# A megakernel of two attention layers and two expert layers: band projections with the tokens normalised by ScalarE, the value bias folded into the output bias, the values split from PSUM, the transposes moved among the products, and the loads in another order

## The diff under test

ScalarE normalises the tokens, as scale times token plus shift, two chunks ahead; GpSimd makes the shift (minus mean times reciprocal root) with two more small operations per chunk. The values get no bias: each softmax row sums to one, so `bv` enters through `bv @ Wo.T`, made once by a float32 product and added to the output bias. ScalarE then takes the values' high halves straight from PSUM, and VectorE the low ones, also from PSUM, in place of GpSimd. TensorE transposes the next chunk after the query and key products and ahead of the value products. The tables `cos` and `sin` move from ScalarE's queue to the sync queue and are split by chunk; tokens and tables are ordered by first use and waited for one by one.

```diff
...
-        self.bob = sb("bob", [P, D])
+        self.bob, self.bv, self.bvB = sb("bob", [P, D]), sb("bv", [P, 1]), sb("bvB", [P, P])
...
@@ -138,10 +140,29 @@
...
         sp.dma_start(self.bob[:], io["bo"].rearrange("(a n) -> a n", a=1).broadcast_to([P, D])).then_inc(self.loaded, 16)
+        sp.dma_start(self.bv[:], io["bvA"]).then_inc(self.loaded, 16)
...
+    LOADED = 8 * 16
...
+    def widen(self, nc, act):
+
+        act.wait_ge(self.loaded, self.LOADED)
+        act.wait_ge(self.cleared, 1)
+        nc.scalar.activation(self.bvB[:], self.bvB[:], ACT.Identity, bias=self.bv[:], scale=0.0).then_inc(self.widened, 1)
...
+    def bias_product(self, nc, pe, bank):
+
+        pe.wait_ge(self.widened, 1)
+        nc.tensor.matmul(bank, self.bvB[:], self.wo32[:], start=True, stop=True).then_inc(self.multiplied, 1)
...
+    def set_bias(self, nc, dve, bank):
+
+        dve.wait_ge(self.multiplied, 1)
+        nc.vector.tensor_tensor(self.bob[:], self.bob[:], bank, ALU.add).then_inc(self.biased, 1)
...
-        pool.wait_ge(self.loaded, 7 * 16)
+        pool.wait_ge(self.loaded, self.LOADED)
...
-                for a, b, loaded in ((0, 2, x_first), (2, NCH // 2, x_loaded), (NCH // 2, NCH, x_loaded)):
+                def load_x(a, b, loaded):
                     sp.dma_start(X[:, a * TPC:b * TPC, :], xt[:, a * TPC:b * TPC, :]).then_inc(loaded, 16)
+
+                def load_tables(h):
+                    cols = slice(h * CH, (h + 1) * CH)
+                    sp.dma_start(cos[:, :, cols], io["cos"][:, :, cols]).then_inc(tables[h], 16)
+                    sp.dma_start(sin[:, :, cols], io["sin"][:, :, cols]).then_inc(tables[h], 16)
+
+                load_x(0, 2, x_first)
+                load_tables(0)
+                load_x(2, 4, x_next[0])
+                load_tables(1)
+                load_x(4, NCH, x_next[1])
                 late.load(sp, io)
                 late.copy_masks(sp)
                 stack(sp, (0, STACKED_FIRST), Q4, K4, qk, qk_hi, qk_lo, stacked, batch_stacked)
...
-                pool.sem_inc(v_lo, 1)
...
-                pool.wait_ge(zeroed, 2)
+                nc.gpsimd.memset(late.bvB[:], 0.0).then_inc(late.cleared, 1)
+                pool.wait_ge(zeroed, 3)
...
@@ -230,6 +264,10 @@
                     nc.gpsimd.tensor_tensor(vare[:, h], mv[:, h, :, 1], epsc[:], ALU.add).then_inc(eps_added, 1)
                     pool.wait_ge(eps_added, c + 1)
                     nc.gpsimd.tensor_tensor(rstd[:, h], vare[:, h], halfneg[:], ALU.pow).then_inc(rstd_ready, 1)
+                    nc.gpsimd.tensor_tensor(shift[:, h], mv[:, h, :, 0], minus[:], ALU.mult).then_inc(shift_part, 1)
+                    pool.wait_ge(rstd_ready, c + 1)
+                    pool.wait_ge(shift_part, c + 1)
+                    nc.gpsimd.tensor_tensor(shift[:, h], shift[:, h], rstd[:, h], ALU.mult).then_inc(shift_ready, 1)
...
-                    pool.wait_ge(v_hi, c + 1)
-                    nc.gpsimd.tensor_tensor(
-                        V[:, ds(c * 8, 8), 1, :, 0:DA], v32[:].rearrange("p w (h d) -> p w h d", d=DA),
-                        V[:, ds(c * 8, 8), 0, :, 0:DA], ALU.subtract).then_inc(v_lo, 1)
...
-                act.dma_start(bias[:], io["biasA"]).then_inc(const_loaded, 16)
-                act.dma_start(bvb[:], io["bv"].rearrange("(a n) -> a n", a=1).broadcast_to([P, D])).then_inc(const_loaded, 16)
-                act.dma_start(cos[:], io["cos"]).then_inc(const_loaded, 16)
-                act.dma_start(sin[:], io["sin"]).then_inc(const_loaded, 16)
-                act.wait_ge(weights_loaded, 32)
+                act.dma_start(bias[:], io["biasA"]).then_inc(weights_loaded, 16)
+                act.wait_ge(weights_loaded, 48)
                 nc.scalar.activation(whi[:], w32[:], ACT.Copy).then_inc(weights_hi, 1)
+
+                def normalise(c, h):
+                    act.wait_ge(shift_ready, c + 1)
+                    act.wait_ge(xhat_transposed, c)
+                    for j in range(TPC):
+                        ins = nc.scalar.activation(xh[:, j, :], X[:, TPC * c + j, :], ACT.Identity,
+                                                   bias=shift[:, h, j:j + 1], scale=rstd[:, h, j:j + 1])
+                    ins.then_inc(xhat_ready, 1)
...
-                def chunk(b, h, last=False):
+                def chunk(b, h, more=True):
                     c = chunks_of_batch * b + h
-                    if not last:
+                    if more or h == 0:
                         xT_high(b + h, 1 - h)
                     for n, name in enumerate("qk"):
                         act.wait_ge(rotated, 2 * c + n + 1)
                         nc.scalar.activation(qk[name, "h"][:, ds(c * CH, CH)], rot[:, n, :], ACT.Copy).then_inc(qk_hi, 1)
-                    act.wait_ge(v_biased, 1 + c + 1)
-                    nc.scalar.activation(V[:, ds(c * 8, 8), 0, :, 0:DA], v32[:].rearrange("p w (h d) -> p w h d", d=DA),
-                                         ACT.Copy).then_inc(v_hi, 1)
-
+                        if n == 0:
+                            act.wait_ge(v_done, 1 + c + 1)
+                            nc.scalar.activation(V[:, ds(c * 8, 8), 0, :, 0:DA], psV[:].rearrange("p w (h d) -> p w h d", d=DA),
+                                                 ACT.Copy).then_inc(v_hi, 1)
+                            if more:
+                                normalise(c + 2, h)
+                            elif h == 0:
+                                late.widen(nc, act)
+
+                normalise(0, 0)
                 xT_high(0, 0)
+                normalise(1, 1)
                 with act.Fori(0, B - 1) as b:
                     for h in range(chunks_of_batch):
                         chunk(b, h)
-                chunk(B - 1, 0)
-                chunk(B - 1, 1, last=True)
+                for h in range(chunks_of_batch):
+                    chunk(B - 1, h, more=False)

...
-                dve.sem_inc(v_biased, 1)
+                dve.sem_inc(v_lo, 1)
...
-                def normalise(c, h):
-                    dve.wait_ge(rstd_ready, c + 1)
-                    dve.wait_ge(xhat_transposed, c)
-                    for j in range(TPC):
-                        ins = nc.vector.tensor_scalar(xh[:, j, :], X[:, TPC * c + j, :], mv[:, h, j, 0:1],
-                                                      rstd[:, h, j:j + 1], ALU.subtract, ALU.mult)
-                    ins.then_inc(xhat_ready, 1)
...
-                    if more or h == 0:
-                        normalise(c + 1, 1 - h)
...
-                    dve.wait_ge(v_done, 1 + c + 1)
-                    dve.wait_ge(v_lo, 1 + c)
-                    nc.vector.tensor_tensor(v32[:], psV[:], bvb[:, None, :].broadcast_to([P, 8, D]),
-                                            ALU.add).then_inc(v_biased, 1)
+                    if not more and h == 1:
+                        late.set_bias(nc, dve, psX[:, 0:P])
+                    dve.wait_ge(v_hi, c + 1)
+                    nc.vector.tensor_tensor(
+                        V[:, ds(c * 8, 8), 1, :, 0:DA], psV[:].rearrange("p w (h d) -> p w h d", d=DA),
+                        V[:, ds(c * 8, 8), 0, :, 0:DA], ALU.subtract).then_inc(v_lo, 1)

                 dve.wait_ge(x_first, 16)
                 stats_of(0, 0)
                 stats_of(1, 1)
-                normalise(0, 0)
                 dve.wait_ge(weights_hi, 1)
                 nc.vector.tensor_tensor(wlo[:], w32[:], whi[:], ALU.subtract).then_inc(weights_lo, 1)
-                dve.wait_ge(const_loaded, 64)
-                dve.wait_ge(x_loaded, 2 * 16)
                 xT_low(0, 0)
-                with dve.Fori(0, B - 1) as b:
+                dve.wait_ge(x_next[0], 16)
+                for h in range(chunks_of_batch):
+                    dve.wait_ge(tables[h], 32)
+                    chunk(0, h, True)
+                dve.wait_ge(x_next[1], 16)
...
-                    pe.wait_ge(v_biased, 1 + c)
+                    if last:
+                        late.bias_product(nc, pe, psX[:, 0:P])
+                    else:
+                        transposes(c + 1)
+                    pe.wait_ge(v_lo, 1 + c)
...
-                    if not last:
-                        transposes(c + 1)
-
-                pe.wait_ge(weights_loaded, 32)
+
+                pe.wait_ge(weights_loaded, 48)
+                pe.wait_ge(zeroed, 5)
+                transposes(0)
                 pe.wait_ge(weights_lo, 1)
-                pe.wait_ge(zeroed, 4)
-                transposes(0)
...
-        "bv": f["L0_attn_a_bv"],
+        "bvA": c(f["L0_attn_a_bv"][:, None]),
...
```

More of the change, by code:

```diff
@@ L128, in __init__ @@
         self.wo32, self.woh, self.wol = sb("wo32", [P, D]), sb("woh", [P, D], F16), sb("wol", [P, D], F16)
-        self.bob = sb("bob", [P, D])
+        self.bob, self.bv, self.bvB = sb("bob", [P, D]), sb("bv", [P, 1]), sb("bvB", [P, P])
         self.loaded, self.prepared, self.masked = st.sem("late_loaded"), st.sem("late_prepared"), st.sem("late_masked")
```

(24 more changed lines are left out.)

## The program it belongs to

```python
x = hidden_state                                  # (4, 1024, 128)
h = (x - mean(x)) / sqrt(var(x) + 1e-5)           # per token, no gain
q, k, v = rope(h @ Wq.T + bq), rope(h @ Wk.T + bk), h @ Wv.T + bv
scores = q k^T / sqrt(8), over the own block of 64 and the one before, masked to a band
x = x + (softmax(scores) @ v) @ Wo.T + bo
...
x = x + experts(layernorm(x))
x = x + full_attention(layernorm(x))
x = x + experts(layernorm(x))
```

## Where the time went without the edit

| | us |
|---|---|
| median of 3 runs | 1717.37 |
| lowest, highest | 1709.72, 1717.58 |
| the profiled execution's own time | 1718.13 |
| its span in the trace | 1716.3 |
| DVE (VectorE) busy | 1314.7 (77%) |
| PE (TensorE) busy | 1364.8 (80%) |
| ACT (ScalarE) busy | 995.5 (58%) |
| POOL (GpSimd) busy | 1124.2 (65%) |
| mean granted clock of TensorE, share of full | 0.912 |

### Its profile

One profiled execution on the slowest core, in us unless ns is written; L12 is line 12 of the kernel. 1 busy time (PEld: TensorE's weight loads), 2 busy tenths in 40 slices (PEclk: granted clock), 3 DMA queues, 4 the chain that ended last, 5 costly groups with the idle time before them and its releaser, 6 DMA issues. The chain is left out here.

```text
span 1716.3 us, 35553 instructions
## 1 busy us (share of the span) xinstructions
PE 1364.8 (80%) x11891; PEld 754.5 (44%) x11891; DVE 1314.7 (77%) x2610; ACT 995.5 (58%) x2256; POOL 1124.2 (65%) x873
## 2 busy tenths in 40 slices
PE   4558888642699924799999999999999989579991
PEld 2346666541689822122223322233222222369991
DVE  6979999775478737577777997888987888667783
ACT  1359999641577712355555666556655665367771
POOL 5567777464771554377777888788888787181755
PEclk9889999955899965799999999999999999789996
DMA  5326000024898811111110011101110111258992
GB/s 148 86 64 208 0 0 0 3 101 124 267 296 264 274 56 36 25 25 25 25 25 16 23 25 26 27 18 28 29 31 19 25 25 50 60 189 255 292 294 78
DMA packets 102266, 152.83 MB, mean 89 GB/s; under 512 B 25080, under 2 KB 70648, under 8 KB 101624
## 3 DMA queue, kind: packets, MB, share of 16 engines
q1 hardware_dynamic: 77816, 117.92, 24.2%
q0 software_dynamic: 8192, 16.79, 3.0%
q10 hardware_dynamic: 16128, 16.46, 2.8%
HBM read 89.22 MB, written 35.55 MB: 73 GB/s over the span
## 5 line engine op out<-in xcount | busy, mean ns | idle before, releaser
L2131 POOL TENSOR_TENSOR bh_Es<-bh_Es,bh_E 128x1024 f32<-128x1024 f32 x186 | 461.5, 2481 | 37.5 <-ACT bh_E L2330 18.2
L2330 ACT ACTIVATE bh_E<-bh_psS 128x512 f32<-128x512 f32 x512 | 277.3, 594 | 216.1 <-PE bh_psS L2207 210.3
L2231 PE MATMUL bh_psO<-bh_E,bh_V 128*64 128x512 f32 x1024 | 277.1, 620 | 0.0
L2412 DVE TENSOR_REDUCE bh_Mx<-bh_psA 128x1 f32<-128x512 f32 x352 | 233.0, 686 | 24.1 <-PE bh_psA L2186 15.9
L2202 PE MATMUL bh_psS<-bh_QH,bh_KH 128*128 128x512 f16 x512 | 193.1, 387 | 7.1 <-ACT bh_E L2330 3.3
L2207 PE MATMUL bh_psS<-bh_QL,bh_K 128*128 128x512 f16 x512 | 190.9, 383 | 5.3 <-ACT bh_QL L2321 1.8
L461 POOL TENSOR_TENSOR a_Qx<-band_Q,band_headm 128x1024 f16<-128x1024 f16 x64 | 121.1, 1892 | 59.6 <-PE a_psS L622 59.6
L496 ACT ACTIVATE a_E<-a_psS,a_nb 128x128 f32<-128x128 f32 x512 | 148.5, 400 | 8.2 <-DVE a_nb L535 8.2
L2128 POOL TENSOR_TENSOR bh_Es<-bh_E 128x1024 f32<-128x1024 f32 x31 | 73.0, 2354 | 113.9 <-ACT bh_E L2330 111.3
L2406 DVE SCALAR_TENSOR_TENSOR bh_QL<-bh_psA,full_bkq,bh_KH 128x512 f16<-128x512 f32 x64 | 48.0, 750 | 102.8 <-ACT bh_KH L2314 96.8
L2412 DVE TENSOR_REDUCE bh_Mx<-bh_psO 128x1 f32<-128x512 f32 x160 | 109.7, 685 | 18.3 <-PE bh_psA L2186 17.9
(11 more groups left out here) (443 smaller groups left out, 4212.3 us busy)
## 6 DMA issues: line engine op xcount, KB each, us to landing
f1m_wbuf<-scratch_wblk SPq DMA_DIRECT2D x53, 514.0 KB
f2m_wbuf<-scratch_wblk SPq DMA_DIRECT2D x50, 514.0 KB
bh_QH<-bh_KH SPq DMA_DIRECT2D x64, 128.0 KB
f1m_xs<-scratch_xs SPq DMA_DIRECT2D x53, 128.0 KB, 4.6
scratch_y<-f1m_ysb ACTq DMA_DIRECT2D x53, 128.0 KB
f2m_xs<-scratch_xs SPq DMA_DIRECT2D x53, 128.0 KB, 4.6
scratch_y<-f2m_ysb ACTq DMA_DIRECT2D x53, 128.0 KB
bh_K<-bh_KH SPq DMA_DIRECT2D x32, 128.0 KB
```

What stands on the lines that cost most here:

```text
L2131: engine.tensor_tensor(Es[:], Es[:], E[:, t, :], ALU.add).then_inc(summed, 1)
L2231: ins = nc.tensor.matmul(psO[s][DB * a:DB * (a + 1), :], V[:, s, t, :], E[:, t, a * HALF:(a + 1) * HALF], start=(t == 0), stop=(t == KT - 1))
L2330: nc.scalar.activation(E[:, t, a * HALF:(a + 1) * HALF], score_bank(u, t, a)[:], ACT.Exp, scale=SCALE_B).then_inc(exp_done, 1)
L2412: V_.tensor_reduce(Mx[:, i // 2, i % 2:i % 2 + 1], row_bank(u % 2, i), AX_X, ALU.max).then_inc(max_done, 1)
```

## Measured

Faster: a run takes 1.0% less time than it did.

| | before | after |
|---|---|---|
| median, us (4 runs each) | 1717.47 | 1699.03 |
| lowest to highest | 1709.72 to 1720.86 | 1696.68 to 1699.08 |
| the profiled execution's own time | 1718.13 | 1699.07 |
| first operation of the next stage (band attention) | 100.79 | 84.48 |
| first operation of the full attention's first stage | 645.37 | 629.00 |

The ratio of after to before is 0.9896, 95% interval 0.9861 to 0.993: 18.4 us between the medians. Between the two profiled executions it is 19.1 us. Of these, 16.3 lie in the projections' stage (100.79 to 84.48), and they are still there at the full attention (645.37 to 629.00, 16.4); the other 2.7 come in stages that the change does not touch, and are less than the runs of before differ among themselves.

What follows compares the result with a forecast made beforehand. VectorE was taken to bound the projections' stage, then two sequences' stacking transfers to end it: barrier from 99.4 to 82.5 us, about 17 us gained, 1717.4 - 17 = 1700.4, say 1701 us, range 1692 to 1709.

Steps and rivals of the forecast that it cites:

- The stage was bound by VectorE, and by its compute at the end: Projections' stage: VectorE busy 19.66 of 20 us; the stage ended at 99.4 us with GpSimd's last low halves of the values.
- Normalising is 18.4 us of VectorE's work, and its move to ScalarE takes 2.8 us off a middle chunk: Projections: 18.4 us of VectorE's work over eight chunks goes to ScalarE, busy 5.83 of 20 us; about 2.8 us less per middle chunk.
- The values stay one VectorE pass of the same length: Projections, values: VectorE's other pass over them stays, making the low half instead of adding the bias.
- A middle chunk takes 7.2 us: Projections, middle chunks: each shrinks by about 2.8 us, from about 10 to 7.2 us.
- The third reciprocal root, behind the late constants on GpSimd, holds the second chunk, whose key low half ends at 32.5: Start of projections: ScalarE's third-chunk normalising and the keys' high half wait on GpSimd's root; key low half moves from 41.0 us.
- the sum for the transfers: End of projections: two sequences' stacking starts when the second chunk is done, 32.5 + 50 = 82.5 us.
- VectorE no longer waits 7.65 us for all tokens and tables: Start of projections: VectorE's 7.65 us wait for all tokens and tables goes away.
- Stacking takes 25.0 us per sequence whatever the engines do, and two of them end the stage at 82.5; the gain is 17 us and not over 20: End of projections: compute gains more than 20 us, but stacking transfers move the barrier only from 99.4 to 82.5 us.
- The stages behind run as before: Stages after the projections: no change in their time, so only the projections' gain of about 17 us counts.

## Afterwards

### Why the time came out as predicted, and which of its reasons did not hold

The main cause of the 18.4 us (1717.47 to 1699.03, ratio 0.9896): VectorE's work per chunk in the projections shrank from 10.07 to 7.64 us, the stage's compute ended at 76.0 us instead of 99.4, and the barrier behind it, now held by the stacking transfers, opened at 84.5 instead of 100.8. In the order in which parts of the change were put back, the larger part of this comes from GpSimd's subtraction for the values' low halves, which is gone: it had run beside VectorE's normalising and stretched it from 1.08 to 2.83 us in every middle chunk, and it had stood last at the end of the stage.

Parts of the change put back one after another, by the time at which the next stage opens, in one trace of each kernel:

| kernel | next stage opens, us | step |
|---|---|---|
| before | 100.8 | |
| only loads and transposes changed | 99.8 | 1.0 |
| and the values' path | 88.1 | 11.7 |
| and the normalising on ScalarE (the whole change) | 84.5 | 3.6 |
| and one sequence fewer stacked in the stage | 77.5 | 7.0 |

The steps hold in this order, and they are not clean prices. With the new loads and the normalising on VectorE, as in the second and third row, the second chunk's normalising fell beside GpSimd's clearing of `V` and took 6.1 us (1.42 before the change), and in every second chunk VectorE waited 0.7 to 2.3 us for the transposed tokens; in the middle chunks the kernel before has no such wait, and the whole change one of 0.33. Of the 3.6 us of the last step but one, 2.5 are the later start of the stacking transfers (36.30 us against 33.78). ScalarE's normalising with the old values' path was not tried, so how the 15.3 us of the two steps would divide in the other order is open.

- *The stage was bound by VectorE, and by its compute at the end.* Right: before the change VectorE had no idle time from 30 to 80 us, and the next stage opened 1.4 us after GpSimd's last operation; with the loads and transposes alone changed, the next stage opened only 1.0 us sooner, and the kernel took 1718.92 us, a ratio to before of 1.0005 (0.9988 to 1.0023).

- *Normalising is 18.4 us of VectorE's work, and its move to ScalarE takes 2.8 us off a middle chunk.* This is the step that failed. The 2.8 us were read from the trace as work, but 1.75 of them were time in which VectorE was held up beside a busy GpSimd; at 1.08 us a chunk the work is 8.6 of the 18.4 us. With the normalising alone put back on VectorE it took 1.08 us, the next stage opened at 88.1 (95.5 was expected), and the kernel took 1701.58 us. With the values' path put back too it took 2.82 us again and the stage opened at 99.8. With a useless GpSimd subtraction of the same size in place of the values' one it took 2.57 us, and the stage opened at 100.6. The Trainium skill, in "SBUF — State Buffer", section "Who interferes with whom", says that `tensor_scalar` on VectorE can enter a mode that takes the port pair shared with GpSimd, and that whichever of the two engines comes first then holds it for its whole instruction. By that rule one of the four operations would wait out GpSimd's 2.2 us and the rest go on after it; the traces agree: before, GpSimd's operation ran from 41.65 to 43.85, the third of the four lasted from 41.8 to 43.9, 2.09 us, the other three took 0.32 to 0.35, and the last ended at 44.18.

- *The values stay one VectorE pass of the same length.* Right: 1.22 us as the bias was added, 1.23 as the low half is subtracted. What the prediction did not price is the two gains from taking the low half off GpSimd: the stretch of the normalising, and the tail, as before the change GpSimd's last subtraction ended 3.2 us after VectorE's last operation (99.4 against 96.2).

- *A middle chunk takes 7.2 us.* Measured 7.64. The sum took off 2.8 us in full; 2.4 came off, as VectorE now stands idle for 0.26 to 0.37 us before the values' low half in each middle chunk. That the chunk came so near does not bear out the price: two causes at once, the move and the subtraction that is gone, took the time away.

- *The third reciprocal root, behind the late constants on GpSimd, holds the second chunk, whose key low half ends at 32.5.* The time was near (33.6), the reason failed. GpSimd came to its constants, at 20.46 us, straight out of its clearing of `V` and `K4` and with no wait for them. And with two of these clearings moved so that the root came 1.83 us sooner, the key low half ended only 0.39 us sooner and the next stage opened at 84.43 against 84.48. VectorE set the second chunk: it waited 2.51 us for that chunk's transposed tokens and then worked without a gap from 21.0 to 32.8 us. That the 32.5, from which the sum for the transfers starts, came so near is luck.

- *VectorE no longer waits 7.65 us for all tokens and tables.* Right, and small: with the loads of before put back it waited 6.96 us, and the next stage opened 1.9 us later.

- *Stacking takes 25.0 us per sequence whatever the engines do, and two of them end the stage at 82.5; the gain is 17 us and not over 20.* Right, and this made the number. The two stood 24.94 us apart (24.9 to 25.0 in all seven traces with two sequences in this stage), the next stage opened at 84.48, the gain in the stage was 16.3 us, and with only one sequence stacked there it opened at 77.45, 1.3 us after the last compute. The transfers also hid how much each engine was worth: the compute ended 8.4 us before the barrier opened, so an error of 0.4 us per chunk did not reach it.

- *The stages behind run as before.* Right within what runs differ: from the opening of the next stage to the full attention it took 544.6 us before and 544.5 after. The 2.7 us beyond the stage in the profiled pair arise later, and their cause is open.

### What to carry to other kernels

A row's mean duration is what the operation took there, not what it costs: where it varies between stretches (1.12 us for the first four normalising operations before, 2.83 for those in the middle), look at what GpSimd ran at that time before pricing a move by it. Then price each stage by all chains that end at its barrier, transfers among them: a compute gain of 23 us was worth 16.3 here, because the stacking transfers took over. After the gain the cheap next step was on that chain, one sequence's transfers moved behind the barrier for 7.0 us.

### What the runs showed of the hardware

Which operations of the two engines hold each other up differs from pair to pair. GpSimd clearing a tile did stretch VectorE's `tensor_scalar`: with the normalising put back on VectorE, the second chunk's four operations fell beside the clearing of `V` and took 6.09 us.

```profile
13.86 6.09 DVE L344 TENSOR_SCALAR a_xh<-X,a_mv,a_rstd 128x128 f32<-128x128 f32 x4
```
```profile
14.22 4.86 POOL L278 MEMSET band_V<- 128x1024 f16 x1
```

VectorE's addition of two SBUF tiles (the rotation's last step), on the other hand, took its usual 0.69 us beside the same clearing in the changed kernel, but 2.37 us beside GpSimd's subtraction in the kernel before. Timelines of after, then of before:

```profile
17.80 0.69 DVE L376 TENSOR_TENSOR a_rot<-a_t 128x512 f32<-128x512 f32 x1
```
```profile
15.40 4.90 POOL L282 MEMSET band_V<- 128x1024 f16 x1
```
```profile
90.10 2.37 DVE L340 TENSOR_TENSOR a_rot<-a_t 128x512 f32<-128x512 f32 x1
```
```profile
89.86 2.06 POOL L241 TENSOR_TENSOR band_V<-a_v,band_V 128x1024 f16<-128x1024 f32 x1 [0.53 <-ACT band_V L285]
```

The Trainium skill, in "SBUF — State Buffer", section "Who interferes with whom", states that a VectorE operation with two inputs in SBUF contends with a GpSimd operation that reads SBUF, and not with one that only writes it. The traces agree, with 0.69 against 2.37 us. ScalarE's normalising, four operations of 128 x 128, took 1.64 us in the changed kernel, more than VectorE's 1.08 without GpSimd beside it.
